# Mixture-of-experts rows scattered back to token order per tile, and one whole-precision second product per dense step instead of two

**Trace summary.** How to read it: one execution, slowest core, us unless ns; L and a number is a source line. 1 busy time by engine, 2 the same in 40 slices (tenths; PEclk the granted TensorE clock), 3 DMA queues, 4 the chain that set the end, 5 groups by cost and what they waited for, 6 DMA issues and landing times. The chain is left out here.

```text
span 354.9 us, 7112 instructions
## 1 busy us (share of the span) xinstructions
PE 339.5 (96%) x2105; PEld 195.5 (55%) x2106; DVE 241.4 (68%) x728; ACT 238.3 (67%) x424; POOL 166.3 (47%) x167
## 2 busy tenths in 40 slices
PE   8889999999999999999989989989998999998994
PEld 5566653444444445455454445437897998543441
DVE  0355637877755676988888668347699897365774
ACT  1585566777777775767867747747687888765661
POOL 5499998200002764626866856810023500177720
PEclk9999999999999999999999999989999999999999
DMA  7649932520007656325553300131243322552321
GB/s 210 214 105 416 400 126 74 162 81 2 0 8 197 154 143 151 70 89 102 178 142 115 78 21 24 41 89 32 77 127 110 111 64 71 136 144 83 83 52 59
DMA packets 47232, 40.27 MB, mean 113 GB/s; under 512 B 7011, under 2 KB 41427, under 8 KB 47067
## 3 DMA queue, kind: packets, MB, share of 16 engines
q1 hardware_dynamic: 44600, 35.99, 35.2%
q0 software_dynamic: 1568, 3.18, 3.3%
q10 hardware_dynamic: 1026, 0.65, 0.6%
HBM read 28.14 MB, written 11.67 MB: 112 GB/s over the span
## 5 line engine op out<-in xcount | busy, mean ns | idle before, releaser
L725 DVE SCALAR_TENSOR_TENSOR l<-bank,h 128x512 f16<-128x512 f32 x118 | 80.3, 683 | 20.3 <-ACT h L713 18.1
L701 ACT ACTIVATE bank<-bank,b1f 128x512 f32<-128x512 f32 x80 | 52.9, 661 | 57.0 <-PE bank L618 56.9
L667 PE MATMUL bank<-h,w 128*128 128x512 f32 x160 | 82.6, 598 | 0.0
L794 POOL TENSOR_TENSOR acc<-acc,tmp 128x512 f32<-128x512 f32 x32 | 42.4, 1325 | 70.5 <-DVE tmp L772 58.7
L713 ACT ACTIVATE h<-bank 128x512 f16<-128x512 f32 x108 | 64.2, 595 | 3.7 <-PE bank L657 1.2
L701 ACT ACTIVATE h<-bank,b1f 128x512 f32<-128x512 f32 x80 | 54.9, 687 | 6.4 <-PE bank L618 5.4
L616 PE MATMUL bank<-xh,whl 128*128 128x512 f16 x128 | 48.6, 380 | 0.9 <-DVE l L725 0.6
L617 PE MATMUL bank<-xl,whl 128*128 128x512 f16 x128 | 48.6, 379 | 0.0
L618 PE MATMUL bank<-xh,whl 128*128 128x512 f16 x128 | 48.6, 379 | 0.0
L694 ACT ACTIVATE bank<-bank,b1f 128x256 f32<-128x256 f32 x76 | 30.8, 443 | 15.5 <-PE bank L595 13.3
L1895 POOL DMA_INDIRECT whl<-sorted_out,idx x24 | 23.2, 967 | 31.5 <-PE bank L667 24.4
(11 more groups left out here) (220 smaller groups left out, 657.1 us busy)
## 6 DMA issues: line engine op xcount, KB each, us to landing
Gs<-gates SPq DMA_DIRECT2D x40, 256.0 KB, 5.0
wraw<-in_w SPq DMA_DIRECT2D x16, 512.0 KB, 4.0
sorted_in<-zer SPq DMA_DIRECT2D x14, 448.0 KB, 6.1
wraw<-sorted_in SPq DMA_DIRECT2D x19, 128.0 KB, 2.2
sorted_out<-yo SPq DMA_DIRECT2D x19, 128.0 KB, 1.8
first<-in_xtm SPq DMA_DIRECT2D x1, 1024.0 KB, 8.4
mg<-in_gbc SPq DMA_DIRECT2D x8, 128.0 KB
w<-in_w SPq DMA_DIRECT2D x8, 128.0 KB, 2.3
```

What stands on the lines that cost most here:

```text
L667: pe.matmul(o[:, :], w2[:, e, j * 128:j * 128 + 128], h32[:, nfull[u] % NH, :], start=(c == 0), stop=(c == 3))\
L701: act.activation(o, bank[u % 4][:, :], ACT.Gelu if layer else ACT.Gelu_apprx_tanh, bias=b1f[layer][:, e * 4 + c:e * 4 + c + 1], scale=1.0 ...
L725: dve.scalar_tensor_tensor(l16[:, slot(u), :], bank[u % 4][:, :], HS, h16[:, slot(u), :], ALU.mult, ALU.subtract).then_inc(s_lo, 1)
L794: eng.tensor_tensor(a, a, tmp[:, i % NTMP, :], ALU.add).then_inc(s_acc, 1)
```

**Timings so far.**

| | before |
|---|---|
| median of 3 runs | 356.56 us (355.7 to 357.98) |
| profiled execution, its own time | 356.69 us |
| its span | 354.9 us |
| PE busy | 339.5 us, 96% |
| DVE busy | 241.4 us, 68% |
| ACT busy | 238.3 us, 67% |
| POOL busy | 166.3 us, 47% |
| granted TensorE clock, mean | 0.995 |
| 24 scatters by expert (L1813), first and last start | 166.1 and 226.1 us |
| 24 gathers (L1895), first and last start | 309.0 and 338.3 us |
| PE idle at 324 to 325 us, around a transpose of gathered rows (L1918) | 1.01 us, then 0.36 us |

**Reference program.**

```python
# block 0: x = x + ffn0(cond0(x))
h = gelu_tanh(einsum('bld,ehd->bleh', x, w1) + b1)
y = einsum('bleh,edh->blde', h, w2) + b2.T
out = einsum('blde,ble->bld', y, gates)
...
# block 1: x = x + ffn1(cond1(x))
probs = softmax(einsum('bld,de->ble', xn, gate_w))
w, idx = top_k(probs, 2)
w = w / sum(w)
h = gelu(einsum('bld,edh->eblh', xn, w1) + b1)
out_e = einsum('eblh,ehd->ebld', h, w2) + b2
output = einsum('ble,ebld->bld', cw, out_e)      # cw: w at the two chosen experts
```

**Patch.** A sorted row now carries, beside its two half-precision parts, the number of the row of the result that it belongs to (two for a token, one for each choice); rows of a tile that no token fills get the number of a spare row. Each tile's result is written by two indirect scatters on GpSimd, of 128 rows each, straight to token order. After the last tile three plain loads, one for each group, bring the rows back. The 24 gathers, and the VectorE operations that made their row numbers, are gone. In the scatter by expert each choice has its own copy of the row. Four input and five result buffers take the place of three. Of the whole-precision second products, the one of chunk 0 stays in each dense step (it was chunks 0 and 2); chunk 2 takes the split form. The scaling of the last steps' float32 weights goes from GpSimd to ScalarE, at half the width.

```diff
-FULL = [(0, 2), (0, 2)]
+FULL = [(0, 2), (0,)]
+RW = 2 * D + 2
-NY = 3
+NXR = 4
+NY = 5
...
-        scx = nc.dram_tensor("sorted_in", [E * CAP + TS, 2 * D], F16, kind="Internal").ap()
-        scy = nc.dram_tensor("sorted_out", [NTL * TS, D], F32, kind="Internal").ap()
-        xs = sb("xs", [128, TA, 2 * D], F16)
+        scx = nc.dram_tensor("sorted_in", [E * CAP + TS, RW], F16, kind="Internal").ap()
+        scy = nc.dram_tensor("sorted_out", [2 * N + NTL * TS, D], F32, kind="Internal").ap()
+        xs32 = sb("xs", [128, 2 * 8 * RW // 2])
+        xs = xs32[:, :].bitcast(F16).rearrange("p (r k t d) -> p r k t d", r=2, k=2, t=4)
+        xsd = xs32[:, :].bitcast(I32).rearrange("p (r k t d) -> p r k t d", r=2, k=2, t=4)
+        dstc = sb("dstc", [128, 8 * GA + ZC + 2 * NTL], I32)
...
-                raw = t["w_1"][:, e, 512:1024].rearrange("p (c n) -> p c n", c=4)[:, FULL[1][0]:4:2, :]
-                sp.dma_start(w2[:, e, 0:256].rearrange("p (c n) -> p c n", c=2), raw).then_inc(s_w2b[e], 16)
+                sp.dma_start(w2[:, e, 0:128], t["w_1"][:, e, 512:640]).then_inc(s_w2b[e], 16)
             return fn
 
         def scale_w2b(e):
-            def fn(pool):
-                pool.wait_ge(s_w2b[e], 16)
-                pool.tensor_scalar(w2[:, e, 0:256], w2[:, e, 0:256], WS * HS, None, ALU.mult).then_inc(s_w2f, 1)
+            def fn(act):
+                act.wait_ge(s_w2b[e], 16)
+                act.activation(w2[:, e, 0:128], w2[:, e, 0:128], ACT.Copy, scale=WS * HS).then_inc(s_w2f, 1)
             return fn
 
         for e in range(E):
             at("sp", US + 8.2 + 2.0 * e, load_w2b(e))
-            at("pool", US + 14.2 + 2.0 * e, scale_w2b(e))
+            at("act", US + 14.3 + 2.0 * e, scale_w2b(e))
...
+            pool.wait_ge(t_zm, 3)
+            pool.tensor_copy(zer[:, :].bitcast(I32).rearrange("p (c d) -> p c d", c=ZC)[:, :, D:D + 1],
+                             dstc[:, 8 * GA:8 * GA + ZC].unsqueeze(2)).then_inc(t_zd, 1)
...
-                return xs[:, 4 * g:4 * g + 4, k * D:k * D + D]
+                return xs[:, g % 2, :, :, k * D:k * D + D]
...
+                if g >= 2:
+                    act.wait_ge(t_sc[g - 2], 16 * 8)
+                o = bank[mb[("nb", g)][0]][:, :].rearrange("p (t d) -> p t d", t=4).unsqueeze(1).to_broadcast([128, 2, 4, D])
                 act.activation(rows_of(0), o, ACT.Copy, scale=XS).then_inc(m_xh, 1)
...
+                dve.tensor_copy(xsd[:, g % 2, :, :, D:D + 1], dstc[:, 8 * g:8 * g + 8].rearrange("p (k t) -> p k t", k=2).unsqueeze(3))
+                o = bank[mb[("nb", g)][0]][:, :].rearrange("p (t d) -> p t d", t=4).unsqueeze(1).to_broadcast([128, 2, 4, D])
                 dve.scalar_tensor_tensor(rows_of(1), o, XS, rows_of(0), ALU.mult, ALU.subtract).then_inc(m_xs, 1)
...
-                pool.indirect_dma_start(scx, bass.IndirectOffsetOnAxis(idx[:, k, i:i + 1], 0), xs[:, i, :], None)\
-                    .then_inc(t_sc, 16)
+                pool.indirect_dma_start(scx, bass.IndirectOffsetOnAxis(idx[:, k, i:i + 1], 0), xs[:, g % 2, k, i % 4, :], None)\
+                    .then_inc(t_sc[g], 16)
...
-        spread("dve", "dve", US + 12.3, 0.4, place_parts)
...
+                own = 8 * GA + ZC + 2 * i
+                eng.wait_ge(t_xr[i % NXR], 16 * (i // NXR + 1))
+                eng.tensor_tensor(ixy[:, 2 * i:2 * i + 2].unsqueeze(2), xrd[:, i % NXR, :, :], dstc[:, own:own + 2].unsqueeze(2), ALU.min)
...
-                    dve.wait_ge(t_ys[i % NY], 16 * (i // NY))
+                    dve.wait_ge(t_ys[i % NY], 32 * (i // NY))
...
-            def sp_out(sp):
-                sp.wait_ge(t_yo, i + 1)
-                sp.dma_start(scy[i * TS:i * TS + TS, :].rearrange("(z p) d -> p z d", p=128),
-                             yo[:, i % NY, :].rearrange("p (z d) -> p z d", z=2)).then_inc(t_ys[i % NY], 16)
-
-            at("sp", p - 1 if i < NX else tpos(i - NX) + 0.5, sp_in)
+            def to_tokens(z):
+                def fn(pool):
+                    pool.wait_ge(t_yo, i + 1)
+                    pool.indirect_dma_start(scy, bass.IndirectOffsetOnAxis(ixy[:, 2 * i + z:2 * i + z + 1].bitcast(U32), 0),
+                                            yo[:, i % NY, z * D:z * D + D], None).then_inc(t_ys[i % NY], 16)
+                return fn
...
-            at("sp", US + 2 * i + 1 + LAG + 1.7, sp_out)
+            for z in range(2):
+                at("pool", US + 2 * i + 1 + LAG + 1.6 + 0.8 * z, to_tokens(z))
...
-        def gather(i, k):
-            n = 2 * i + k
-
-            def fn(pool):
-                if n == 0:
-                    for z in range(NY):
-                        pool.wait_ge(t_ys[z], 16 * ((NTL + NY - 1 - z) // NY))
-                    pool.wait_ge(t_pl, 1)
-                    pool.wait_ge(s_m2, US)
-                pool.indirect_dma_start(yg[:, n, :], None, scy, bass.IndirectOffsetOnAxis(idx2[:, k, i:i + 1], 0))\
-                    .then_inc(t_yg[i], 16)
-            return fn
+        def collect(g):
+            def fn(sp):
+                if g == 0:
+                    sp.wait_ge(s_m2, US)
+                    for y in range(NY):
+                        sp.wait_ge(t_ys[y], 32 * ((NTL + NY - 1 - y) // NY))
+                sp.dma_start(yg[:, 8 * g:8 * g + 8, :].rearrange("p (t k) d -> p t (k d)", t=4),
+                             scy[1024 * g:1024 * g + 1024, :].rearrange("(t p k) d -> p t (k d)", t=4, p=128)).then_inc(t_yg[g], 16)
+            return fn
+
+        for g in range(GA):
+            at("sp", UD + LAG + 2.4 + 0.1 * g, collect(g))
...
-                dve.wait_ge(t_yg[i], 32)
+                if i % 4 == 0:
+                    dve.wait_ge(t_yg[i // 4], 16)
...
+    p = np.arange(128)[:, None, None]
+    dst = [((4 * g + np.arange(4)[None, None, :]) * 128 + p) * 2 + np.arange(2)[None, :, None] for g in range(GA)]
+    dst.append(np.full((128, ZC), 1 << 20))
+    dst.append(2 * N + p * 2 * NTL + np.arange(2 * NTL)[None, None, :])
+    dstc = np.concatenate([x.reshape(128, -1) for x in dst], axis=1).astype(np.int32)
```

More of the change, by code:

```diff
@@ L237, in build_adaln_ffn @@
         oh2 = sb("oh2", [128, 2, 4, E])
-        region = sb("region", [128, E])
-        zer = sb("zer", [128, ZC * D])
+        zer = sb("zer", [128, ZC * RW // 2])
         e8 = sb("e8", [128, 4, E])
@@ L242, in build_adaln_ffn @@
         idx = sb("idx", [128, 2, TA], U32)
-        pk2 = sb("pk2", [128, 2, TA])
-        idx2 = sb("idx2", [128, 2, TA], U32)
+        ixy = sb("ixy", [128, NTL * 2], I32)
         it256 = sb("it256", [128, NTL])
@@ L251, in build_adaln_ffn @@
         wr = wraw[:, :, :].rearrange("p a n -> p (a n)")
-        xr = wr.bitcast(F16)[:, 0:NX * 512].rearrange("p (k z d) -> p k z d", k=NX, z=2)
+        xr = wr.bitcast(F16)[:, 0:NXR * 2 * RW].rearrange("p (k z d) -> p k z d", k=NXR, z=2)
+        xrd = wr.bitcast(I32)[:, 0:NXR * RW].rearrange("p (k z d) -> p k z d", k=NXR, z=2)[:, :, :, D:D + 1]
         xt = sb("xt", [128, NX, 2 * TS], F16)
@@ L321, in build_adaln_ffn @@
         t_ix = sem("t_ix")
-        t_pl = sem("t_pl")
+        t_zd = sem("t_zd")
         t_te = sem("t_te")
@@ L325, in build_adaln_ffn @@
         t_zm = sem("t_zm")
-        t_sc = sem("t_sc")
-        t_xr = [sem(f"t_xr{i}") for i in range(NX)]
+        t_sc = [sem(f"t_sc{g}") for g in range(GA)]
+        t_xr = [sem(f"t_xr{i}") for i in range(NXR)]
         t_tr = sem("t_tr")
@@ L331, in build_adaln_ffn @@
         t_ys = [sem(f"t_ys{i}") for i in range(NY)]
-        t_yg = [sem(f"t_yg{i}") for i in range(TA)]
+        t_yg = [sem(f"t_yg{g}") for g in range(GA)]
         t_mo1 = sem("t_mo1")
@@ L476, in build_adaln_ffn @@
         MO = UD + 4.0
-        WP = [MO + AT["weigh"] + 1.7 * i for i in range(TA)]
+        WP = [MO + AT["weigh"] + 1.0 + 1.6 * i for i in range(TA)]
         BP = [US - 0.46, US - 0.44, US + 5.1]
@@ L1023, in build_adaln_ffn @@
         at("act", -101, act_loads)
-        for name in ("bias", "gw1", "fgc", "iota8", "sort", "lang"):
+        for name in ("bias", "gw1", "fgc", "iota8", "sort", "lang", "dst"):
             load_sem(name)
@@ L1037, in sp_consts @@
             sp.dma_start(it256[:, :], t["it256"]).then_inc(ld["sort"], 16)
-            sp.dma_start(region[:, :], t["region"]).then_inc(ld["sort"], 16)
+            sp.dma_start(dstc[:, :], t["dstc"]).then_inc(ld["dst"], 16)
             sp.dma_start(off16[:, :], t["off16"]).then_inc(ld["sort"], 16)
@@ L1045, in fn, with pool_spare @@
                 if i == 0:
-                    sp.wait_ge(t_zm, 3)
+                    sp.wait_ge(t_zd, 1)
                 sp.dma_start(zr[i, :, :], zer[:, :].bitcast(F16)).then_inc(t_z, 16)
             return fn
+        def pool_spare(pool):
+            pool.wait_ge(ld["dst"], 16)
+            pool.wait_ge(t_zm, 3)
+            pool.tensor_copy(zer[:, :].bitcast(I32).rearrange("p (c d) -> p c d", c=ZC)[:, :, D:D + 1],
+                             dstc[:, 8 * GA:8 * GA + ZC].unsqueeze(2)).then_inc(t_zd, 1)
```

(41 more changed lines are left out.)

**Outcome.** The edit saved 0.5% of the run time.

The kernel took 354.67 us (median of 20 runs, 353.28 to 356.46) against 356.60 us before (20 runs, 354.64 to 357.98): ratio 0.995, 95% interval 0.9936 to 0.9965. The profiled execution took 354.67 us, its span 352.8 us against 354.9.

A forecast was written before the change was run, and what follows sets the result against it. The prediction took TensorE to bound the dense stages. It summed -6.3 us (products), +1.5 us (tile stage) and -1.4 us (end wait) to -6.2 us, giving 350.4 us, range 345.5 to 357.

The forecast's parts named there:

- the number of products: Dense steps: one whole-precision product per step becomes a half-precision triple, 40 times, offering TensorE 8.8 us less.
- the other terms as they were given (+1.5, -1.4): Tile stage: 1.5 us charged for scatters, small minimum and doubled row evictions; end: 1.4 us gained as the gathered-row wait goes.
- Keeping most of it in all forty steps: Dense steps: 6.3 of the 8.8 us offered is kept, despite an added VectorE eviction and ScalarE high part each.
- a full VectorE from 160 to 200 us: Dense steps there: VectorE rises from 33.91 to 38.7 of 40 us, so no gain; about half of it just before.
- 1.4 us for TensorE's stand at a late gathered row: End: the 5.67 us wait for gathered rows, which let TensorE stand 1.4 us, goes with three loads.
- The 1.5 us charged for 38 scatters, a small minimum per tile and wider evictions: Tile stage: scatters of 1.25 us each, 47.5 us in all, fit barely on GpSimd; 1.5 us lost with the VectorE work.
- The rival, in which late scatters hold the tiles: Tiles: GpSimd falls behind, VectorE stalls 19 x 0.5 = 9.5 us, about 360 us; slower by over 1% had chance 0.13.

**Why the prediction missed.**

The kernel became 0.5% faster (354.67 us against 356.60), while 350.4 us were forecast. The direction was right, and the time lies inside the range of 345.5 to 357 us; the gain was less than a third of the forecast one.

**The step that failed: the number of products.** The prediction took the change for one in every dense step: 40 products at 0.86 - 0.64 = 0.22 us, of which it kept 6.3 us. The list that names the whole-precision chunks has an entry for each block, and the change shortened the second alone. Eight products changed (the trace has 144 records of them instead of 160), which offers 8 x 0.22 = 1.7 us. With that number and the other terms as they were given (+1.5, -1.4) the sum is -1.6 us, 355.0 us, and 354.67 were measured. The price of one product was right (0.215 us from start to start in the last steps). That this sum comes so close is in part luck: its terms for the rows and the gathers, +1.5 and -1.4 us, measured +1.26 and -2.00, as follows.

**Keeping most of it in all forty steps was wrong as well.** A kernel with the change in all forty took 356.44 us, no better than before (ratio 0.9999). Its TensorE work fell by 6.6 us against that of the changed kernel, and the end came 1.5 us later, since TensorE's idle time grew by 8.1 us: it waits 6.0 us for the low parts that VectorE makes, against 0.9, and nearly 3 us longer for other results of VectorE and ScalarE. The prediction looked for a full VectorE from 160 to 200 us, and expected no gain there. Around that stretch there was a loss (4.06 us against the kernel before, from 153 to 215 us, where the changed kernel lost 1.27), and long waits begin much earlier, at 64 us, where VectorE is busy for three quarters of the time, since in its fixed order two low parts of 0.68 us come one behind the other between other work. So a busy share well under one was no sign that there was room for one eviction more.

**The end of the gathers was worth more than its wait.** The prediction gave 1.4 us for TensorE's stand at a late gathered row. With the rows' new way alone (tiles scattered straight to token order and three loads at the end, both whole-precision products kept) the kernel took 355.58 us, ratio 0.9993, and the stretch from the tiles' end to the last chunk shortened by 2.00 us, 1.86 of it at a single late row, where TensorE stood behind the transpose and then behind a low part that VectorE made only after the weighing. With the cheaper products alone it shortened by 0.91 us, of 1.5 that seven of them offer before the last chunk starts (the eighth gains nothing); with both by 3.48 us. So by the starts in one profile of each the products give 1.48 us where the gathers are gone and 0.91 where they are not: there TensorE stood in front of three transposes of gathered rows instead of one. The measured times are too wide to confirm this difference: the products alone made the kernel 1.28 us faster (0.4 to 2.3).

**The scatters cost nothing.** The 1.5 us charged for 38 scatters, a small minimum per tile and wider evictions was near the loss, but for another cause than was put first. From the first tile's product to the first of the last dense steps it took 63.00 us before (236.27 to 299.27) and 62.87 after (237.82 to 300.69), although GpSimd's work in the busiest stretch rose from 6.66 to 15.59 of 20 us. TensorE's clock fell at the beginning of both stretches by the same amount (a mean of 0.91 from 230 to 250 us), so they can be compared. The rival, in which late scatters hold the tiles and the kernel takes about 360 us, did not happen: GpSimd still waits for VectorE's results, 22.5 us in all. A scatter's record on GpSimd lasts 0.96 us (median), and its rows land at a median of 2.3 us after the issue. That the one is much shorter than the other agrees with what the Trainium skill ("Perfetto Trace Analysis", section "DMA Instruction — SWDGE (GPSIMD)") states: the end of such a record is the end of writing the descriptors, not of the movement.

**The loss is the doubled row evictions.** Each choice of a token needs a copy of its row with its own row number, so ScalarE's eviction grew from 0.60 to 1.02 us and VectorE's from 0.68 to 1.22 us, for each of three groups, and TensorE's next product in that PSUM bank waits for VectorE's, the later of the two: 1.26 us in all before the tiles. With the second copy's data left out (zeros stand in its rows), both evictions at their old width and the scatters as in the changed kernel, that loss is gone and the kernel took 353.22 us (ratio 0.991).

**The main cause of the measured outcome**, then: 3.48 us gained after the tiles, 2.00 of it by ending the gathers' hold on the last dense steps and 1.48 by the cheaper products, which without that came to 0.91; 1.26 us are given back by the doubled evictions. The changed kernel's first dense product also started 0.31 us later in its profile, of which 0.13 was made up; with the products alone, an edit that lies far behind that place, it started 0.38 us later, so this need not come from the change. 2.1 us of the span remain.

**What to carry to other kernels.**

Count in the trace how many instances an edit reaches before pricing one of them: a list with an entry for each stage can look like a list for each step. A cheaper product is kept only where the parts that it needs arrive in time, and in queues of fixed order that is read from the waits at the step, not from busy shares. An eviction that is made twice as wide on its way out of a shared PSUM bank delays the engine that waits for the bank; the second copy could be made from the first one, with the bank already free; this was not tried here.

**What the runs showed that was not expected.**

Where the tiles begin, TensorE's granted clock fell for a short while in five of the six profiles, after the engine had stood still some 1.03 us within a few microseconds of small products: 0.83 of full speed in the stretch from 230 to 240 us before. A float32 product that began at 237.52 us took 1.92 us in place of 1.02, so near the lower of the two levels (1.2 in place of 2.4 GHz). In the kernel with the rows' new way alone the clock stayed at 1.00 in that stretch, though TensorE stood just as long, and from the dense steps ahead of the tiles to those behind them it gained 1.05 us on the kernel before (from 0.89 us late to 0.16 early). This need not come from its change: over 29 executions of the kernel before, the mean granted clock went from 0.987 to 1.00 and the span from 352.8 to 356.6 us. A microsecond of difference between two profiles of these kernels can be that alone.

The window and the product in the timeline of the kernel before, and their like in the kernel with the rows' new way alone:

```profile
230.00:240.00 10.00, 8.97 (x39) 4.17 (x38) 5.20 (x10) 4.39 (x8) 2.40 (x2) 0.83 0.27 79
...
237.52 1.92 PE L667 MATMUL bank<-h,w 128*128 128x512 f32 x2
```

```profile
230.00:240.00 10.00, 8.96 (x46) 4.26 (x44) 5.08 (x12) 5.54 (x10) 2.67 (x3) 1.00 0.38 92
...
237.90 1.02 PE L671 MATMUL bank<-h,w 128*128 128x512 f32 x2
```

VectorE's eviction of 1024 elements took 1216 ns, of 512 elements 682 ns. The Trainium skill ("VectorE: DVE Perf Modes", section "The TRN2 errata — SBUF-src ops pay a fixed extra latency per instruction") gives (N + 151) / 0.96 ns for a float32 addition, an estimate of 1224 and 691 ns; these evictions, which read PSUM and write half precision, agree within about 1%.
